# x in rows of 2 KB, no two-column Sin, and the first conditioning weights issued by ScalarE in a queue of its own

## The chip, the cores and the metric

The kernel runs on the 8 cores of one Trainium2 chip, each core with two of the 16 batch elements and no traffic between them. The time is device microseconds of the slowest of the eight cores. Before the change three runs gave 169.33 us in the median (168.7 to 170.56). The profiled execution took 169.76 us; the hardware profile of its slowest core spans 168.0 us of that.

## The reference

Four layers run one after the other on x (16 x 256 tokens x 256, f32), all conditioned on one vector `cond` (16 x 256).

```python
# layer 0: adaptive layer norm, an S5 state-space layer, then an MLP
mod = t @ Wm + bm                     # shift_a, scale_a, gate_a, shift_ff, scale_ff, gate_ff
y_mod = _ln(y) * (1 + scale_a[:, None]) + shift_a[:, None]
Lam_bar = exp(Lam * exp(log_step))    # complex: a decay and a rotation for each of 64 states
Bu = einsum('bld,pd->blp', y_mod, B_bar)
xs = scan of (Lam_bar, Bu) over the 256 tokens
y = y + gate_a * (2 * (xs @ C.T).real + D_diag * y_mod)
h = gelu(y_norm_modulated @ W1 + b1);  y = y + gate_ff * (h @ W2 + b2)
# layer 1: graph attention over 20 nodes, 16 heads, two directions, mask and label bias
# layer 2: silu(t) @ ada_w modulates two gated MLPs (256 and 512 wide)
# layer 3: FiLM (cond @ w + b) around RMS norm, self-attention over 256 tokens, an MLP 1024 wide
```

What matters here: the first matmul on tokens needs three things. They are the normed x, the first slice of the modulation (`shift_a`, `scale_a`: cond times 256 x 512 weights), and the state matrix `s5_b`. The rotation of the states needs one sine table.

## The kernel before

Each engine has its program written out by hand; semaphores are the only thing that ties them together. Tokens lie on the partitions, two tiles of 128 for each batch element, so X is four tiles of 128 x 256. Weights come through SyncE's queue into their places, or into a ring of four buffers from which ScalarE makes a high part and GpSimd the rest (a matmul in f32r runs three times on such parts).

The start is what the change touches.

- **SyncE** issues every load, in one queue: `cols` (per-partition constants, cond among them), the two halves of X (two token tiles each), `wmod_a` (the weights of shift_a and scale_a, 512 KB), `s5_b`, the first ring piece, `wmod_r`, and so on. X is read with tokens taken as "(t p)", so each partition gets its two tiles as two rows of 1 KB.
- **GpSimd** starts with a memset of `quiet` (zeros) and six more, then diagonals and masks, then the power that gives 1/std for each batch element.
- **TensorE** waits for `quiet` and runs 14 matmuls on it (`first_warm`), whose result nobody reads. Then come `mod_rows_a` (L896: cond times `wmod_a`), 7 more matmuls on zeros, the transposes of the first normed tile (`transposes`, L882), 3 on zeros, `mod_columns("a")` (L932), the second tile, 3 on zeros, and `s5_in_mm` (L973), the first matmul on modulated tokens. The order is fixed: nothing can pass what stands ahead.
- **VectorE** runs the S5 constants in a chain of small operations, with `norm_stats` of the first two tiles between them, then 1/std's inputs, the normed tiles `xn` and the rotation tables.
- **ScalarE** loads its function table, then dt = exp(log_step) as soon as `cols` is there, mag, the sine table's Sin (`s5_trig`), the copy of the modulation row out of PSUM (`mod_rows("a")`, L580), sig = exp(-cond) and a Sin over two columns whose result `early_sin` nobody reads (`cond_exp`), and then the modulation of the tokens (`s5_modulate`, L606).

Of the kernel before, what the change touches and what calls it, by code (L numbers as in the profile page):

```python
# [15 lines left out]
ACT = mybir.ActivationFunctionType  # L16
# [7 lines left out]
P = 128  # L24
BATCH = 16
B = BATCH // CORES
NTOK = 256
T = NTOK // P
NT = B * T
D = 256  # L30
# [81 lines left out]
def build_program(nc, A, out):  # L112
    with ExitStack() as ctx:
        def sb(name, shape, dt=F32):
            return ctx.enter_context(nc.sbuf_tensor(name, shape, dt))

        def sem(name):
            return ctx.enter_context(nc.semaphore(name))
# [5 lines left out]
        X = sb("X", [P, NT, D])  # L124
# [3 lines left out]
        cols = sb("cols", [P, NCOLS])  # L128
# [19 lines left out]
        mag = sb("mag", [P, 1])  # L148
        lam_sq = sb("lam_sq", [P, 1])
        lam_inv = sb("lam_inv", [P, 2])  # L150
        early_sin = sb("early_sin", [P, 2])
        theta = sb("theta", [P, 2])
        theta_k = sb("theta_k", [P, 2])
        kappa = sb("kappa", [P, 10])
# [36 lines left out]
        def place(name, shape, dt, at):  # L191
            return nc.alloc_sbuf_tensor_at(name, shape, dt, offset=at)
# [11 lines left out]
        def group_weights(i, at_):  # L204
            name, _, wide, quads = MOD_GROUPS[i]
            return place(f"wmod_{name}", [P, K, quads * wide * P], F32, at_)

        wmod_a = group_weights(GROUP["a"], region_at["gat"])
# [5 lines left out]
        adj = [place(f"adj{b}", [P, 4 * NONGT, LABELS], I32, adj_at + 4 * b * 4 * NONGT * LABELS) for b in range(B)]  # L214
# [57 lines left out]
        def col(name, n=0):  # L272
            return cols[:, COLS[name][0] + n:COLS[name][0] + n + 1]

        def const(name):
            return cols[:, COLS[name][0]:COLS[name][0] + COLS[name][1]]
# [5 lines left out]
        def w2(part, n, m):  # L282
# [4 lines left out]
        L = {n: sem(f"loaded_{n}") for n in ("small", "x0", "x1", "s5_b", "s5_c", "wmod_a", "wmod_r",  # L287
                                             "bias", "wmod_2", "wmod_3", "w_qpart", "w_gat", "w_att", "adj")}
# [5 lines left out]
        angle_ready, trig_ready, quiet_ready = sem("angle_ready"), sem("trig_ready"), sem("quiet_ready")  # L294
# [88 lines left out]
        @block.sync  # L383
        def _(sp):
            def load(dst, src, s):
                sp.dma_start(dst, src).then_inc(s, 16)

            def load_piece(i):
                if i >= RING:
                    sp.wait_ge(w_lo_ready, i - RING + 1)  # L390
                load(w_ring[:, i % RING, 0:PIECES[i][2]], A[f"piece{i}"], piece_loaded[i % RING])

            def load_bias():
                sp.wait_ge(bias_zeros, 1)
                load(bias_raw[0:QUAD, :, :], A["bias"], L["bias"])

            def load_adj(b):
                load(adj[b][:, :, :].rearrange("p g l -> p (g l)"), A["adj"][b], L["adj"])

            def store(i):  # L400
                sp.wait_ge(x_ready["ff3"], i + 1)
                sp.dma_start(ov[:, i:i + 1, :], X[:, i:i + 1, :]).then_inc(stored, 16)

            xv = A["x"].rearrange("b (t p) d -> p (b t) d", p=P)
            ov = out.rearrange("b (t p) d -> p (b t) d", p=P)
            load(cols[:, :], A["cols"], L["small"])
            load(X[:, 0:T, :], xv[:, 0:T, :], L["x0"])
            load(X[:, T:NT, :], xv[:, T:NT, :], L["x1"])
            load(wmod_a[:, :, :], A["wmod_a"], L["wmod_a"])
            load(s5_b[:, :, :, :], A["s5_b"], L["s5_b"])  # L410
            load_piece(0)
            load(wmod_r[:, :, :], A["wmod_r"], L["wmod_r"])
            load_bias()
            load(s5_c[:, :, :], A["s5_c"], L["s5_c"])
            load_piece(3)
            load_piece(1)
            load_piece(2)
            load_piece(4)
            load(wmod_3[:, :, :], A["wmod_3"], L["wmod_3"])
            load(wmod_2[:, :, :], A["wmod_2"], L["wmod_2"])  # L420
            load(w_qpart[:, :, :], A["w_qpart"], L["w_qpart"])
            load_adj(0)
            load(w_gat_k[:, :, :], A["w_gat_k"], L["w_gat"])
            load_adj(1)
            load_piece(5)
            load_piece(6)
            load_piece(7)
            load_piece(10)
            load_piece(9)
            load_piece(8)  # L430
            load_piece(11)
            load(w_vproj[:, :, :], A["w_vproj"], L["w_att"])
            load_piece(12)
            load_piece(14)
            load_piece(13)
            store(0)
            store(1)
            store(2)
            store(3)
            sp.wait_ge(stored, 16 * NT)  # L440
# [83 lines left out]

        @block.scalar
        def _(act):
            def s5_scalars():
                act.wait_ge(L["small"], 16)
                act.activation(dt_[:, :], col("log_step"), ACT.Exp).then_inc(dt_ready, 1)

            def s5_magnitude():
                act.wait_ge(lam_ready, 1)
                act.activation(mag[:, :], lam_dt[:, :], ACT.Exp).then_inc(mag_ready, 1)

            def cond_exp():
                act.wait_ge(L["small"], 16)
                act.activation(sig[:, :, :], cond[:, :, :], ACT.Exp, scale=-1.0).then_inc(silu_ready, 1)
                act.activation(early_sin[:, :], const("levels"), ACT.Sin, scale=0.0625)

            def s5_trig():  # L540
                act.wait_ge(angle_ready, 4)
# [34 lines left out]
            def mod_rows(name):  # L576
                i = GROUP[name]
                _, _, wide, quads = MOD_GROUPS[i]
                act.wait_ge(mod_row_psum, i + 1)
                act.activation(mod_row[0:QUAD * quads, 0:wide * P], mod_bank(i)[0:QUAD * quads, 0:wide * P], ACT.Copy)\  # L580
                   .then_inc(mod_row_ready, 1)
# [99 lines left out]
            def att_exp(b):  # L681
                act.wait_ge(at_["nmax"], b + 1)
                for t in range(T):
                    act.activation(hT[:, b, t, :], PS[2 + b][:, t * NTOK:(t + 1) * NTOK], ACT.Exp,
                                   bias=nmax[:, b, t:t + 1], scale=D ** -0.5, accum_out=asum[:, b, t:t + 1])\
                        .then_inc(at_["exp_done"], 1)

            s5_scalars()
            s5_magnitude()
            s5_trig()  # L690
            mod_rows("a")
            cond_exp()
            s5_modulate(0, 0)
            s5_modulate(0, 1)
# [145 lines left out]
        def _(pe):  # L840
# [45 lines left out]
            def mod_rows(name, w, c):  # L886

                i = GROUP[name]
                _, _, wide, quads = MOD_GROUPS[i]
                if i:  # L890
                    pe.wait_ge(mod_ready, i)
                if i == GROUP["2"]:
                    pe.wait_ge(h_lo_ready, K)
                for k in range(K):
                    for q in range(quads):
                        mm = pe.matmul(mod_bank(i)[QUAD * q:QUAD * (q + 1), 0:wide * P], c[:, k, :],  # L896
                                       w[:, k, q * wide * P:(q + 1) * wide * P], start=(k == 0), stop=(k == K - 1),
                                       tile_position=(0, QUAD * q), skip_group_check=True)
                mm.then_inc(mod_row_psum, 1)
# [23 lines left out]
            def mod_columns(name):  # L923

                i = GROUP[name]
                _, _, wide, quads = MOD_GROUPS[i]
                pe.wait_ge(mod_row_ready, i + 1)
                if i == 0:
                    pe.wait_ge(consts_done, 4)
                n = QUAD * quads  # L930
                for j in range(wide):
                    tr = pe.transpose(mod_bank(i)[:, j * P:j * P + n], mod_row[0:n, j * P:(j + 1) * P], ident[0:n, 0:n])  # L932
                tr.then_inc(mod_psum, 1)
# [1336 lines left out]
def lay_out(inputs):  # L2270

    g = {k: np.asarray(v) for k, v in inputs.items()}
# [73 lines left out]
    adj = np.ascontiguousarray(np.stack([d0, d1], 1).transpose(0, 3, 1, 2, 4, 5)).reshape(BATCH, P, -1)  # L2346
    own = []
    for core in range(CORES):
        mine = slice(B * core, B * (core + 1))
        mine_cols = cols_.copy()  # L2350
        mine_cols[:, 0:K * QUAD] = np.tile(g["cond_1024"][mine].T.reshape(K, P, B).transpose(1, 0, 2),
                                           (1, 1, QUAD // B)).reshape(P, -1)
        own.append({"x": np.ascontiguousarray(g["x"][mine]), "adj": np.ascontiguousarray(adj[mine]), "cols": mine_cols})
    return a, own


# [13 lines left out]
```

## Time and profile before

| | |
|---|---|
| three runs | 169.33 us median, 168.7 to 170.56 |
| the profiled execution | 169.76 us, of which its slowest core spans 168.0 us |
| outside the span | 1.76 us |
| spans of the eight cores | 166.4 to 168.0 us |
| TensorE busy | 154.4 us (92%) |
| VectorE busy | 118.9 us (71%) |
| ScalarE busy | 108.3 us (64%) |
| GpSimd busy | 53.3 us (32%) |
| moved by DMA | 16.48 MB |

Read it from the top: the metric is the slowest core, so the spans of all cores come first, with the TensorE clock that each was granted. [...]

### The profile page before, as it was taken

How to read it: one execution, taken by the hardware profiler on the slowest of the kernel's cores; microseconds unless marked ns; L12 is line 12 of the kernel's file. 1: busy time of each engine (PE TensorE's matmuls, PEld its weight loads, DVE VectorE, ACT ScalarE, POOL GpSimd, SP SyncE). 2: the span in 40 equal slices, each digit the busy share in tenths (PEclk: the TensorE clock that was granted, in tenths of full speed). 3: DMA queues.
4: the chain of work that ended last, by engine and by line, in shares of the span. 5: the costliest groups of instructions: out<-in, count | busy, mean ns of one | idle time of the engine just before them, and what ended most of it. 6: DMA issues, size and time to landing. Idle time of an engine off the chain costs nothing.

```text
span 168.0 us, 3306 instructions; the slowest of 8 cores (166.4 to 168.0 us)
## 1 busy us (share of the span) xinstructions
PE 154.4 (92%) x1169; PEld 136.4 (81%) x1169; DVE 118.9 (71%) x312; ACT 108.3 (64%) x228; POOL 53.3 (32%) x48
## 2 busy tenths in 40 slices
PE   6579999799999999998998999999889899999993
PEld 2134697587998999996997897999779798999992
DVE  2895778585856979799997458868776677733162
ACT  3345568576867846657185775896749639983840
POOL 8022500896370041972916571010110010600000
PEclk9956999999999999999999999999999999999999
DMA  5899979999002705327000000000000000000012
GB/s 106 220 310 305 320 204 298 304 337 345 13 0 82 296 0 166 105 109 250 0 4 0 0 0 4 0 2 4 0 2 0 0 4 0 0 0 4 0 35 94
DMA packets 5071, 16.48 MB, mean 98 GB/s; under 512 B 544, under 2 KB 1696, under 8 KB 4672
## 3 DMA queue, kind: packets, MB, share of 16 engines
q1 hardware_dynamic: 5056, 16.27, 30.4%
q8 instruction: 10, 0.16, 0.4%
q14 instruction: 5, 0.04, 0.1%
HBM read 15.74 MB, written 0.52 MB: 97 GB/s over the span
## 4 chain that ended last, share of the span: by engine, by line
PE 69%; DVE 19%; DMA 4%; issue 3%; POOL 2%; ACT 1%; SPq 1%; DVEq 0%; ACTq 0%
PE bank L1067 19%; PE bank L1033 19%; PE bank L861 6%; DMA wmod_a<-in_wmod_a 4%; PE bank L882 4%; PE bank L896 3%; PE bank L864 3%; PE bank L870 3%; PE bank L973 2%; PE bank L846 2%; DVE gat_sco L1992 2%; DVE gat_sco L2007 2%; DVE ssum L2014 2%; PE bank L1204 2%; DVE smax L2001 1%
## 5 line engine op out<-in xcount | busy, mean ns | idle before, releaser
L475 POOL TENSOR_TENSOR w_lo_ff<-w_ring,w_hi_ff 128x1024 fp32r<-128x1024 f32 x10 | 24.5, 2465 | 17.1 <-ACT w_hi_ff L574 14.9
L482 POOL TENSOR_TENSOR rstd<-var_eps,half_neg 128x2 f32<-128x2 f32 x12 | 9.0, 753 | 54.0 <-DVE var_eps L1633 28.0
L628 ACT ACTIVATE g_hi<-bank,cols 128x256 fp32r<-128x256 f32 x44 | 18.5, 480 | 11.5 <-PE bank L1033 11.5
L1067 PE MATMUL bank<-w_hi_ff,g_hi 128*128 128x256 f32 x80 | 21.2, 293 | 0.0
L1067 PE MATMUL bank<-w_lo_ff,g_hi 128*128 128x256 f32 x80 | 20.4, 281 | 0.0
L1841 DVE TENSOR_TENSOR g_lo<-bank,g_hi 128x512 fp32r<-128x512 f32 x22 | 14.9, 687 | 4.8 <-ACT bank L636 4.6
L636 ACT ACTIVATE bank<-bank,cols 128x256 f32<-128x256 f32 x44 | 18.0, 461 | 0.0
L1067 PEld LDWEIGHTS bank<-w_hi_ff,g_hi 128*128 128x128 f32 x80 | 15.1, 189 | 0.4
L1033 PE MATMUL bank<-h_hi,w_hi_ff 128*128 128x256 f32 x80 | 14.5, 285 | 0.9 <-ACT h_hi L613 0.7
L1067 PEld LDWEIGHTS bank<-w_lo_ff,g_hi 128*128 128x128 f32 x80 | 15.2, 190 | 0.0
L1033 PE MATMUL bank<-h_hi,w_lo_ff 128*128 128x256 f32 x80 | 14.9, 281 | 0.0
L613 ACT ACTIVATE h_hi<-bank,MH,MS 128x256 fp32r<-128x256 f32 x20 | 10.6, 563 | 5.7 <-PE bank L882 5.6
L870 PE MATMUL bank<-quiet 128*128 128x512 bf16 x34 | 12.8, 513 | 1.4 <-POOL quiet L446 1.4
L1033 PE MATMUL bank<-h_lo,w_hi_ff 128*128 128x256 f32 x80 | 14.0, 284 | 0.0
L1067 PE MATMUL bank<-w_hi_ff,g_lo 128*128 128x256 f32 x80 | 13.9, 284 | 0.0
L1033 PEld LDWEIGHTS bank<-h_hi,w_hi_ff 128*128 128x128 f32 x80 | 11.5, 188 | 1.4 <-issue 1.3
L1033 PEld LDWEIGHTS bank<-h_hi,w_lo_ff 128*128 128x128 f32 x80 | 11.7, 188 | 0.2 <-issue 0.2
L1033 PEld LDWEIGHTS bank<-h_lo,w_hi_ff 128*128 128x128 f32 x80 | 11.2, 188 | 0.8 <-issue 0.6
L1067 PEld LDWEIGHTS bank<-w_hi_ff,g_lo 128*128 128x128 f32 x80 | 11.3, 189 | 0.0
L1834 DVE TENSOR_TENSOR h_lo<-bank,h_hi 128x512 fp32r<-128x512 f32 x10 | 6.9, 689 | 5.6 <-ACT bank L613 5.6
L574 ACT ACTIVATE w_hi_ff<-w_ring 128x1024 fp32r<-128x1024 f32 x10 | 10.4, 1054 | 0.0
L613 ACT ACTIVATE bank<-bank,MH,MS 128x256 f32<-128x256 f32 x20 | 10.3, 542 | 0.0
(246 smaller groups left out, 400.2 us busy)
## 6 DMA issues: line engine op xcount, KB each, us to landing
w_ring<-in_piece SPq DMA_DIRECT2D x14, 512.0 KB, 6.0
wmod_r<-in_wmod_r SPq DMA_DIRECT2D x1, 1536.0 KB, 13.5
wmod<-in_wmod SPq DMA_DIRECT2D x1, 1536.0 KB, 12.8
wmod<-in_wmod SPq DMA_DIRECT2D x1, 1024.0 KB, 8.8
adj<-in_adj SPq DMA_DIRECT2D x2, 440.0 KB, 14.4
X<-in_x SPq DMA_DIRECT2D x2, 256.0 KB, 4.6
wmod_a<-in_wmod_a SPq DMA_DIRECT2D x1, 512.0 KB, 7.2
w_gat_k<-in_w_gat_k SPq DMA_DIRECT2D x1, 512.0 KB, 14.6
```

The lines of the kernel that those rows point to most:

```text
L475: pool.tensor_tensor(piece(w_lo, i), w_ring[:, i % RING, 0:PIECES[i][2]], piece(w_hi, i), ALU.subtract).then_inc(w_lo_ready, 1)
L482: pool.tensor_tensor(rstd[:, own], var_eps[:, own], half_neg[:, :], ALU.pow).then_inc(rstd_ready, 1)
L574: act.activation(piece(w_hi, i), w_ring[:, i % RING, 0:PIECES[i][2]], ACT.Copy).then_inc(w_hi_ready, 1)
L613: act.activation(to, XT[b][:, k * NTOK:(k + 1) * NTOK], ACT.Identity, bias=MH[:, j, k, b:b + 1], scale=MS[:, j, k, b:b + 1]).then_inc(read ...
L628: act.activation(g_hi[b][:, 2 * j + i, :], bank[:, i * NTOK:(i + 1) * NTOK], MLPS[n][1], bias=col(f"{n}_b1", 2 * j + i)).then_inc(g_hi_rea ...
L636: act.activation(bank[:, i * NTOK:(i + 1) * NTOK], bank[:, i * NTOK:(i + 1) * NTOK], MLPS[n][1], bias=col(f"{n}_b1", 2 * j + i)).then_inc( ...
L861: pe.matmul(dst, *p(*part_), start=(start and i == 0 and part_ == parts_[0]), stop=False)
L870: pe.matmul(dst, quiet[:, 0:P], quiet[:, :], start=True, stop=True)
L1033: mm = pe.matmul(dst, w1(w, n, k, m), h[:, b, k, :], skip_group_check=True, start=(part_ == "hi" and m % 2 == 0 and k == 0), stop=(last an ...
L1067: mm = pe.matmul(out_of(n, T * b + t), g[b][:, m, t * P:(t + 1) * P], w2(w, n, m), start=False, skip_group_check=True, stop=(last and m == ...
L1834: dve.tensor_tensor(h_lo[:, b, :, :].rearrange("p k n -> p (k n)"), XT[b][:, :], h_hi[:, b, :, :].rearrange("p k n -> p (k n)"), ALU.subtr ...
L1841: dve.tensor_tensor(g_lo[b][:, 2 * j:2 * j + 2, :].rearrange("p m n -> p (m n)"), PS[2 + u % HBANKS][:, :], g_hi[b][:, 2 * j:2 * j + 2, :] ...
```

## The change

X is laid out ahead of the launch with the partition first and the two tiles of a batch element behind it, so that a partition's two tiles are one row of 2 KB. `early_sin` and its activation go. The load of `wmod_a` leaves SyncE's queue and becomes the first instruction of ScalarE, behind a wait for `quiet_ready`, which GpSimd's first memset raises.

```diff
@@ block.sync
-            xv = A["x"].rearrange("b (t p) d -> p (b t) d", p=P)
             ov = out.rearrange("b (t p) d -> p (b t) d", p=P)
             load(cols[:, :], A["cols"], L["small"])
-            load(X[:, 0:T, :], xv[:, 0:T, :], L["x0"])
-            load(X[:, T:NT, :], xv[:, T:NT, :], L["x1"])
-            load(wmod_a[:, :, :], A["wmod_a"], L["wmod_a"])
+            load(X[:, 0:T, :], A["x"][0], L["x0"])
+            load(X[:, T:NT, :], A["x"][1], L["x1"])
             load(s5_b[:, :, :, :], A["s5_b"], L["s5_b"])
@@ block.scalar
+            def load_first_weights():
+                act.wait_ge(quiet_ready, 1)
+                act.dma_start(wmod_a[:, :, :], A["wmod_a"]).then_inc(L["wmod_a"], 16)
@@ cond_exp
                 act.activation(sig[:, :, :], cond[:, :, :], ACT.Exp, scale=-1.0).then_inc(silu_ready, 1)
-                act.activation(early_sin[:, :], const("levels"), ACT.Sin, scale=0.0625)
@@ ScalarE's order
+            load_first_weights()
             s5_scalars()
             s5_magnitude()
@@ lay_out
-        own.append({"x": np.ascontiguousarray(g["x"][mine]), "adj": ...
+        tok = np.reshape(g["x"][mine], (B, T, P, D)).transpose(0, 2, 1, 3)
+        own.append({"x": np.ascontiguousarray(tok), "adj": ...
```

ScalarE's instructions from its start to the first modulation of tokens, as the difference of the two programs (`dt` is exp(log_step), `sig` is exp(-cond)):

```order
-L525 UNCONDITIONAL_BRANCH [waits barrier_Pool_Activation_PE_DVE_SP_release]
-L529 ACT_TABLE_LOAD
-L529 ACTIVATE dt<-cols 128x1 [waits loaded_small]
-L533 ACTIVATE mag<-lam_dt 128x1 [waits lam_ready]
+L522 UNCONDITIONAL_BRANCH [waits barrier_Pool_Activation_PE_DVE_SP_release]
+L526 DMA wmod_a<-in_wmod_a 128x1024 [waits quiet_ready]
+L530 ACT_TABLE_LOAD
+L530 ACTIVATE dt<-cols 128x1 [waits loaded_small]
+L534 ACTIVATE mag<-lam_dt 128x1 [waits lam_ready]
```

The DMA and its wait stand ahead of the table load and of dt. Further down the same queue, behind the copy of the modulation row:

```order
 L580 ACTIVATE mod_row<-bank 128x128 [waits mod_row_psum]
-L537 ACT_TABLE_LOAD
-L537 ACTIVATE sig<-cols 128x64 [waits loaded_small]
 L538 ACT_TABLE_LOAD
-L538 ACTIVATE early_sin<-cols 128x2
+L538 ACTIVATE sig<-cols 128x64 [waits loaded_small]
 L606 ACTIVATE hT<-bank,MH,MS 128x256 [waits mod_ready,xT_psum] x2
```

Two instructions are gone, the Sin and the table load that it needed. SyncE's queue at its start, before:

```order
L386 DMA cols<-in_cols 128x190
L386 DMA X<-in_x 128x2x256 x2
L386 DMA wmod_a<-in_wmod_a 128x1024
L386 DMA s_1_b<-in_s_b 128x512
L386 DMA w_ring<-in_piece 128x1024
L386 DMA wmod_r<-in_wmod_r 128x3072
```

and now:

```order
L385 DMA cols<-in_cols 128x190
L385 DMA X<-in_x 128x512 x2
L385 DMA s_1_b<-in_s_b 128x512
L385 DMA w_ring<-in_piece 128x1024
L385 DMA wmod_r<-in_wmod_r 128x3072
```

`wmod_a` has left it, so `s5_b` and all that follow are issued one place earlier. TensorE, VectorE and GpSimd have the same instructions in the same order.

## Rows read from the trace of the kernel before

**Rows 1.** Spans of cores 1, 3 and 5 and their mean granted TensorE clock.

```profile
core 1: 168.0 us, clock 0.980
core 3: 166.4 us, clock 1.000
core 5: 167.1 us, clock 0.990
```

**Rows 2.** Chain of waits, core 1, in order of time: start us, us, what.

```profile
2.21 7.22 DMA wmod_a<-in_wmod_a
...
10.65 3.10 PE bank L870 x7
...
15.37 0.12 PE bank L932
...
16.62 1.97 PE bank L973 x8
```

**Rows 3.** TensorE's timeline, core 3: start us, us, instructions [idle before, releaser].

```profile
1.38 5.60 PE L870 MATMUL bank<-quiet 128*128 128x512 bf16 x14 [1.38 <-POOL quiet L446]
8.54 0.64 PE L896 MATMUL bank<-wmod_a,cols 128*32 128x128 f32 x16 [1.56 <-DMA wmod_a<-in_wmod_a]
9.12 1.68 PE L870 MATMUL bank<-quiet 128*128 128x512 bf16 x7
12.13 0.44 PE L882 MATMUL bank<-ident,xn 128*128 128x128 f32 x2 [1.32 <-DVE xn L1634]
...
13.05 0.27 PE L932 MATMUL bank<-ident,mod_row 128*128 128x128 f32 x1
...
15.02 1.97 PE L973 MATMUL bank<-hT,s_b 128*128 128x256 f32 x8 [0.83 <-ACT hT L606]
```

**Rows 4.** The same view, core 1.

```profile
9.56 1.08 PE L896 MATMUL bank<-wmod_a,cols 128*32 128x128 f32 x16 [3.26 <-DMA wmod_a<-in_wmod_a]
```

**Rows 5.** The same view, core 5.

```profile
9.52 0.64 PE L896 MATMUL bank<-wmod_a,cols 128*32 128x128 f32 x16 [2.10 <-DMA wmod_a<-in_wmod_a]
...
15.58 1.97 PE L973 MATMUL bank<-hT,s_b 128*128 128x256 f32 x8 [0.28 <-ACT hT L606]
```

**Rows 6.** The same view, core 4.

```profile
12.41 0.44 PE L882 MATMUL bank<-ident,xn 128*128 128x128 f32 x2 [1.09 <-DVE xn L1634]
```

**Rows 7.** Stretches of core 1: busy time by engine, then PEclk, DMA share, GB/s.

```profile
5.00:6.00 1.00, 1.00 (x6) 0.39 (x4) 0.86 (x5) 0.53 (x1) 0.00 (x0) 1.00 0.83 122
8.00:9.00 1.00, 0.00 (x0) 0.00 (x0) 0.89 (x6) 0.00 (x0) 0.00 (x0) 0.67 0.85 268
9.00:10.00 1.00, 0.43 (x10) 0.47 (x13) 0.93 (x5) 0.00 (x0) 0.27 (x1) 0.50 1.21 326
...
15.00:16.00 1.00, 1.00 (x8) 0.56 (x6) 0.41 (x3) 0.09 (x1) 0.00 (x0) 0.92 0.80 266
```

**Rows 8.** A stretch of core 5, the same view.

```profile
10.50:11.00 0.50, 0.50 (x3) 0.19 (x2) 0.47 (x3) 0.49 (x1) 0.50 (x1) 0.58 0.79 254
```

**Rows 9.** VectorE's timeline, core 1.

```profile
3.81 0.18 DVE L1659 TENSOR_TENSOR lam_dt<-cols,dt 128x1 f32<-128x1 f32 x1
...
6.06 0.43 DVE L1800 BATCH_NORM_STATS2 stats<-X 128x6 f32<-128x256 f32 x1
...
11.66 0.41 DVE L1634 TENSOR_SCALAR xn<-X,mv,rstd 128x256 f32<-128x256 f32 x1
```

**Rows 10.** ScalarE's timeline, core 1.

```profile
2.89 0.20 ACT L529 ACTIVATE dt<-cols 128x1 f32<-128x1 f32 x1 [0.81 <-DMA cols<-in_cols]
...
12.57 1.28 ACT L538 ACT_TABLE_LOAD   x1
...
15.91 1.02 ACT L606 ACTIVATE hT<-bank,MH,MS 128x256 f32<-128x256 f32 x2 [1.85 <-DVE MS L1637]
```

**Rows 11.** SyncE's queue, core 1: issue of X's two transfers.

```profile
1.24 0.93 SPq L386 DMA_DIRECT2D X<-in_x  x2
```

**Rows 12.** Tile X, core 1: issue to landing of its two transfers.

```profile
DMA to landing us min/median/max: 3.9/4.6/5.3
```

More of the change, by code:

```diff
@@ L150, in build_program @@
         lam_inv = sb("lam_inv", [P, 2])
-        early_sin = sb("early_sin", [P, 2])
         theta = sb("theta", [P, 2])
@@ L2352, in lay_out @@
                                            (1, 1, QUAD // B)).reshape(P, -1)
-        own.append({"x": np.ascontiguousarray(g["x"][mine]), "adj": np.ascontiguousarray(adj[mine]), "cols": mine_cols})
+        tok = np.reshape(g["x"][mine], (B, T, P, D)).transpose(0, 2, 1, 3)
+        own.append({"x": np.ascontiguousarray(tok), "adj": np.ascontiguousarray(adj[mine]), "cols": mine_cols})
     return a, own
```

## The prediction

> **What bounds the kernel now.** I read four things in this order. First the spans of all cores, since the slowest is the metric: core 1 needs 168.0 us, core 3 only 166.4, core 5 167.1 [rows 1]. Then TensorE's timeline in each, up to the first matmul on modulated tokens (L973). It starts at 16.62 us in core 1 [rows 2], at 15.02 in core 3 [rows 3] and at 15.58 in core 5 [rows 5]. Span less start is 151.38, 151.38 and 151.52 us: after L973 all cores take the same time, and what they differ in is made before it. So the time of a run is the latest start of L973 over eight cores, plus 151.4, plus the 1.76 us outside the span (169.76 less 168.0). This sum is made against the profiled 169.76; the median shown is 169.33, 0.4 less.
>
> Third, what makes the start late. In core 1 the chain of waits goes through the load of `wmod_a`, issued at 2.21 and landed 7.22 later, at 9.43 [rows 2]. [...]
>
> Fourth, the floor. Core 3 is not waiting for `wmod_a` in the end. Its transposes wait for `xn`, which VectorE makes at the end of a chain that begins with `cols` and leaves it no gap, at 11.66 us [rows 9]. The transposes start at 12.13 in core 3 and at 12.41 in core 4 [rows 3, 6], where the chain runs 0.28 later. L932 starts 0.92 behind them, and L973 waits 0.83 us for ScalarE's `hT` [rows 3]. Nothing in the change touches this chain, so 15.02 and, in the later cores, 15.3 are the earliest starts: 15.3 + 151.4 + 1.76 = 168.5 us is about the best a run can give, 168.2 if every core were like core 3.
>
> **The change part by part.**
>
> *The Sin of two columns and its table load.* The load took 1.28 us, from 12.57 to 13.85 in core 1, and the activation about as little as dt's 0.20. ScalarE then stood idle for 1.85 us before `hT`, waiting for VectorE [rows 10]. The removal is worth 0: the cover is the wait for the modulation. If that cover went, at most 1.5 us would be at stake, but the modulation can't come before the floor above.
>
> *`wmod_a` on ScalarE.* `quiet` is ready at 1.38 us at the latest, when TensorE starts on it [rows 3]. The issue moves from 2.21 to about 1.4, 0.8 us earlier. Landing: at least 0.8 earlier if the DMA engines share out the same bytes, 8.6 us; at the most it flows alone at the 326 GB/s of 9 to 10 us [rows 7], 512 KB in 1.6 us behind the roughly 2.1 us that `cols` needs from issue to its reader (0.81 to 2.89, [rows 10] for the reader, the issue being 0.43 ahead of X's), so 5.1 us. I take 7.4: the 0.8 us, and 1.2 us from X (next part).
>
> *X in rows of 2 KB.* While X flows the core moves 122 GB/s at a DMA share of 0.83; with rows of 4 KB it moves 268 at 0.85 [rows 7]. The 512 KB of X stand for about 3.4 us of transfer at 150 GB/s. Rows of 2 KB are between the two; 230 GB/s would take 2.2 us, 1.2 less. Bounds: 0 and 1.8.
>
> *What ScalarE's table load and dt now wait for.* The load starts at about 1.4 + 0.46 (X's two issues take 0.93 [rows 11]) = 1.86 instead of 0.8 and ends at 3.14, so dt runs at 3.14 instead of 2.89 [rows 10] and is done at 3.34. VectorE's first reader of dt starts at 3.81, directly behind other work [rows 9]. That work covers it with 0.4 us to spare: cost 0. If the issue took 1 us on ScalarE, 0.1 us would show.
>
> *SyncE's later loads* come 0.46 us earlier each. No matmul in the rows waits for them: worth 0.
>
> *What the earlier landing does.* TensorE's 14 first matmuls end at 6.3 (core 1: 9.56 less 3.26) to 7.4 (core 5: 9.52 less 2.10) [rows 4, 5]. With `wmod_a` there at 7.4, L896 and the seven matmuls are through 2.26 us later (core 3: 8.54 to 10.80 [rows 3]), at 9.7. `xn` does not come earlier, so now TensorE stands idle from 9.7 to 12.13 or 12.41: 2.4 to 2.7 us in one piece. The idle time has not gone. It has moved from ahead of L896 to behind it. Core 5 fell after 2.10 us of it, core 3 did not after 1.56 and 1.32, so I expect the fall in most cores, but late in this gap.
>
> Price in the slowest core, where `xn` allows 12.41: transposes and three matmuls on zeros take at most 2 x 0.92 = 1.84 at half the clock, L932 at 14.2. From there, L932, two transposes and three on zeros take 1.14 at the full clock (13.05 to 15.02 less 0.83 [rows 3]) and up to 2.28 at half, unless the clock comes back on the way. The other path, L932 to L973 through VectorE and ScalarE, takes 1.25 (15.37 to 16.62 [rows 2]) and gives 15.5. Between 15.5 and 16.5 I take 16.0.
>
> **Sum.** 16.0 instead of 16.62 is 0.6 less: 169.76 - 0.6 = 169.2 us, or 16.0 + 151.4 + 1.76 = 169.2. Against the median of 169.33 that is no change.
>
> **The rivals.**
>
> 1. *The idle stays in two pieces and no core falls.* If `wmod_a` lands at 8.6, TensorE idles 1.2 to 2.3 us before L896 and 1.3 or so before `xn`, which is core 3's pattern. Starts 15.02 to 15.3: 168.2 to 168.5 us. [...] Against it: X's cheaper rows. [...]
>
> 2. *The fall comes as late as L973.* Then the matmuls at L973 take 3.94 us instead of 1.97, and what follows is slow too. Core 1's lower level lasted almost 7 us, core 5's left 15.58 untouched. At half speed for 3.4 us, 1.7 us are lost: 15.3 + 1.7 = 17.0, or 170.2 us. This is what a gap that ends at 12.4 could do, if the clock answers a microsecond behind.
>
> 3. *The first half of X comes late, slower than before.* VectorE takes its first X statistics at 6.06, without a gap [rows 9], and X is issued at 1.24 and, half of 0.93 later, at 1.71 [rows 11]; of 3.9 and 5.3 us to landing [rows 12] only 3.9 fits, so the first half is there at 5.14: 0.9 us of slack. Now `wmod_a`'s 512 KB start beside it. If they go wholly ahead, at 268 GB/s, X is late by 1.9 less 0.9 less the 0.7 that its longer rows save: 0.3 us, and 1.0 if these save nothing. Every later step of VectorE moves with it. On top of the start at 16.0 that is 169.5 to 170.2, on top of rival 2 up to 171.2. It decides from the point where X lands behind 6.06. [...]
>
> 4. *The change doesn't land the load earlier at all.* Then the time stays at 169.3 to 169.8.
>
> **Chances and numbers.** Forecast (168.8 to 169.5) 0.40; rival 1 0.22; rival 2 (169.6 to 170.4) 0.18; rival 3 (169.5 to 171.2) 0.14; rival 4 0.06. The predicted time is 169.2. The range is 168.3 to 170.6: from just under the floor to rival 2 with some of rival 3. One per cent, 1.7 us, is about what a measurement of this kernel can tell from no change. Faster than 167.6 lies under the floor in every case; 0.05 for a floor that moves. Slower than 171.0 takes rivals 2 and 3 together, or a core that starts late for all of these: 0.09. The rest, 0.86, is within 1%.
>
> **What would show it.** Right: L896 starts directly behind the 14 matmuls or below 8 us; a gap of over 2 us before the first transposes, with their wait on `xn` in all cores; granted clock 0.5 behind 10 us in several of them; L973 between 15.3 and 16.1; 151.4 us from there to the end. Wrong: transposes of the first tile earlier than 12.1, a gap in VectorE's timeline ahead of the X statistics, dt's reader waiting, or a length behind L973 other than 151.4.

## The result, and the profile after

The kernel now takes 171.75 us (median of 11 runs), the one before 169.73 us (median of 11). The ratio is 1.0124, with an interval of 1.0096 to 1.0153: slower by 1.2%. The forecast was 169.2, in a range up to 170.6, with 0.09 for slower by over 1%. It was wrong. In some executions of every kernel here the cores of a die run at a lower granted clock (mostly a mean of 0.81 to 0.85 in the lowest core) and the time is mostly 6 to 9% longer: the ratios and intervals leave these out, the medians hold them (for the kernel with the filled gap below, the median is 176.06 us for that reason).

The profiled execution took 171.24 us, 1.74 of it outside the span. Spans and granted clocks, to be read against [rows 1]:

```profile
core 1: 169.5 us, clock 0.980
...
core 3: 168.1 us, clock 1.000
...
core 5: 168.9 us, clock 0.989
core 6: 168.6 us, clock 1.000
```

Core 3 never loses the clock, as before, and yet it needs 1.7 us more than its 166.4. So a slower TensorE is not all of it. VectorE's timeline shows what else there is (start us, us, instruction, [idle before, releaser]), in core 1:

```profile
7.36 0.43 DVE L1801 BATCH_NORM_STATS2 stats<-X 128x6 f32<-128x256 f32 x1 [0.80 <-DMA X<-in_x]
...
12.97 0.41 DVE L1635 TENSOR_SCALAR xn<-X,mv,rstd 128x256 f32<-128x256 f32 x1
```

and in core 5:

```profile
7.77 0.43 DVE L1801 BATCH_NORM_STATS2 stats<-X 128x6 f32<-128x256 f32 x1 [1.74 <-DMA X<-in_x]
```

Before, the first statistics stood at 6.06 with no gap [rows 9]. Now they wait for X in seven of eight cores, by 0.46 to 1.74 us (core 0 has no gap), and start at 6.07 to 8.16. `xn` moves with them: 12.97 in core 1, where core 1 had it at 11.66. Of these 1.3 us the gap is 0.80; the other 0.5 stands at the head of the same timeline, where the first instruction waits for `cols` until 3.34 (before, 2.89) and the first reader of dt comes at 4.37 (3.81 in [rows 9]).

TensorE's timeline in core 1, up to the first matmul on modulated tokens (L974, which was L973):

```profile
1.38 5.31 PE L871 MATMUL bank<-quiet 128*128 128x512 bf16 x14 [1.38 <-POOL quiet L443]
7.89 0.64 PE L897 MATMUL bank<-wmod_a,cols 128*32 128x128 f32 x16 [1.19 <-DMA wmod_a<-in_wmod_a]
8.47 1.69 PE L871 MATMUL bank<-quiet 128*128 128x512 bf16 x7
13.44 0.69 PE L883 MATMUL bank<-ident,xn 128*128 128x128 f32 x2 [3.28 <-DVE xn L1635]
13.92 1.48 PE L871 MATMUL bank<-quiet 128*128 128x512 bf16 x3
15.20 0.42 PE L933 MATMUL bank<-ident,mod_row 128*128 128x128 f32 x1
...
17.12 3.00 PE L974 MATMUL bank<-hT,s_b 128*128 128x256 f32 x8
```

The same places in core 3:

```profile
8.19 0.64 PE L897 MATMUL bank<-wmod_a,cols 128*32 128x128 f32 x16 [1.73 <-DMA wmod_a<-in_wmod_a]
...
13.71 0.44 PE L883 MATMUL bank<-ident,xn 128*128 128x128 f32 x2 [3.26 <-DVE xn L1635]
...
16.61 1.97 PE L974 MATMUL bank<-hT,s_b 128*128 128x256 f32 x8 [0.83 <-ACT hT L606]
```

Against [rows 3, 4]: `wmod_a` is there 1.67 us earlier in core 1 (7.89, was 9.56) and 0.35 earlier in core 3 (8.19, was 8.54). The idle time stands behind it now, 3.28 and 3.26 us in one piece in front of the transposes. In core 1 it costs the clock, and late. In the stretches of core 1 (busy time by engine, then PEclk, DMA share, GB/s) the fall is within 12 to 13 us, and the stretch from 18 to 19, which holds L974, has a mean of 0.50:

```profile
12.00:13.00 1.00, 0.00 (x0) 0.00 (x0) 0.96 (x4) 0.00 (x0) 0.11 (x1) 0.77 1.03 295
...
18.00:19.00 1.00, 1.00 (x4) 0.81 (x3) 0.00 (x0) 0.45 (x3) 0.88 (x1) 0.50 1.04 365
```

So L974's eight matmuls take 3.00 us, not the 1.97 of [rows 2] and of core 3. Core 1's time adds up from there: it starts L974 at 17.12, and span less start is 152.4, which is 151.4 and the 1.0 lost in L974 itself. 17.12 + 152.4 + 1.74 = 171.2. The chain of waits in core 1 begins (start us, us, what):

```profile
1.24 6.03 DMA X<-in_x
...
17.32 2.80 PE bank L974 x8
```

At its head stood `wmod_a` [rows 2]. Now it is X, whose first half lands 6.03 us after its issue. Only 3.9 of the landing times before fitted it [rows 12].

### The profile page after: what moved, and what is told of

Read it like the earlier page. It is cut to its first block, busy times and chain, and to the rows that moved or that the text cites. A ratio compares the mean times of both kernels' runs of the same rounds, so it can differ in the third digit from the quotient of the medians.

```text
span 169.5 us, 3304 instructions; the slowest of 8 cores (167.1 to 169.5 us)
## 1 busy us (share of the span) xinstructions
PE 154.9 (91%) x1169; PEld 137.0 (81%) x1169; DVE 118.1 (70%) x312; ACT 106.8 (63%) x226; POOL 52.9 (31%) x48
## 4 chain that ended last, share of the span: by engine, by line
PE 67%; DVE 22%; DMA 4%; issue 3%; POOL 2%; ACT 1%; SPq 0%; DVEq 0%
PE bank L1068 19%; PE bank L1034 18%; PE bank L862 6%; PE bank L883 4%; DMA X<-in_x 4%; PE bank L865 3%; PE bank L974 3%; PE bank L897 3%; PE bank L847 2%; DVE stats L1801 2%; DVE gat_sco L1993 2%; DVE gat_sco L2008 2%; PE bank L871 2%; DVE ssum L2015 2%; PE bank L1205 2%
## 5 line engine op out<-in xcount | busy, mean ns | idle before, releaser
L1034 PE MATMUL bank<-h_hi,w_hi_ff 128*128 128x256 f32 x80 | 14.5, 285 | 0.9 <-ACT h_hi L613 0.7
L883 PE MATMUL bank<-ident,xn 128*128 128x128 f32 x48 | 8.8, 296 | 3.8 <-DVE xn L1635 3.6
L883 PEld LDWEIGHTS bank<-ident,xn 128*128 128x128 f32 x48 | 5.6, 148 | 6.5 <-DVE xn L1635 4.7
```

Of the source, the lines that this page charges most:

```text
L883: tr = pe.transpose(XT[b][:, k * NTOK + t * P:k * NTOK + (t + 1) * P], xn[:, i, k * P:(k + 1) * P], ident[:, :])
L1034: mm = pe.matmul(dst, w1(w, n, k, m), h[:, b, k, :], skip_group_check=True, start=(part_ == "hi" and m % 2 == 0 and k == 0), stop=(last an ...
```

## The experiments

My theory after the result (A): `wmod_a` in a queue of its own takes transfer time from the first half of X, which SyncE's queue had served first; VectorE waits, and the late gap takes the clock on top. Theory B: the late clock fall alone makes the time, and X would be late anyway. Theory C: the Sin, or dt behind a longer queue on ScalarE.

**One part at a time, on the kernel before.** The queue alone, with X in its old rows of 1 KB (`load_first_weights` is the change's, on ScalarE behind the wait for `quiet`):

```
-            load(wmod_a[:, :, :], A["wmod_a"], L["wmod_a"])
...
+            load_first_weights()
             s5_scalars()
```

> The kernel before, with only one part of the change: wmod_a is issued by ScalarE behind the wait for quiet. X keeps its rows of 1 KB and the two-column Sin stays. Theory A (wmod_a in a second queue delays the first half of X): VectorE stands idle 0.5 to 1.7 us ahead of its first X statistics in most cores, the latest L973 (on modulated tokens) starts at 17 us or later, 171 to 172 us. Theory B (the rows of 2 KB are what made X late): no gap ahead of the statistics, 169 to 170 us. Theory C (dt came late behind the issue): a gap ahead of lam_dt in VectorE.

172.63 us against 168.95, ratio 1.0204 [1.0167, 1.0240]: more than the whole change costs, and above the 171 to 172 that I expected. VectorE's timeline, core 1:

```profile
9.30 0.43 DVE L1804 BATCH_NORM_STATS2 stats<-X 128x6 f32<-128x256 f32 x1 [3.27 <-DMA X<-in_x]
```

and TensorE's, core 1:

```profile
15.37 0.69 PE L886 MATMUL bank<-ident,xn 128*128 128x128 f32 x2 [5.12 <-DVE xn L1638]
```

The first statistics wait 2.07 to 3.27 us for X in five cores, 0.76 to 1.16 in three; I had expected 0.5 to 1.7. With X's rows of 1 KB the wait is up to 3.27 us, with the 2 KB of the change it was up to 1.74. The rows alone, with x laid out for them ahead of the launch as in the change:

```
-            load(X[:, 0:T, :], xv[:, 0:T, :], L["x0"])
-            load(X[:, T:NT, :], xv[:, T:NT, :], L["x1"])
+            load(X[:, 0:T, :], A["x"][0], L["x0"])
+            load(X[:, T:NT, :], A["x"][1], L["x1"])
```

> The kernel before, with X in rows of 2 KB and nothing else. Theory A: X lands no later than before, the statistics start without a gap, wmod_a lands up to 1 us earlier than the 8.5 to 9.5 us of before, 168.7 to 169.7 us. Theory B: the first half of X lands later than 5.5 us, a gap ahead of the statistics, 171 us or more.

169.43 against 168.95, ratio 1.0012 [0.9988, 1.0036]: nothing. VectorE has no gap, L895 starts at 8.51 to 9.29 (8.54 to 9.56 in [rows 3 to 5]). TensorE in core 5:

```profile
8.59 0.64 PE L895 MATMUL bank<-wmod_a,cols 128*32 128x128 f32 x16 [2.57 <-DMA wmod_a<-in_wmod_a]
```

Alone the longer rows are worth nothing that shows. Beside the second queue, and with the Sin gone, the cost goes from 1.0204 to the 1.0124 of the whole change. A part of this difference is the base, whose median was 168.95 here and 169.73 there; the profiled executions took 172.92 and 171.24. The Sin alone:

```
-                act.activation(early_sin[:, :], const("levels"), ACT.Sin, scale=0.0625)
```

> The kernel before without the Sin of two columns and its table load, nothing else. All theories: ScalarE waits 1.5 us longer for the modulation and nothing else moves; 169.7 us, the ratio to before within 0.3%.

169.85, ratio 1.0034 [1.0005, 1.0063]. The traces show nothing that moved, and the kernel before itself had medians of 168.95 to 170.33 from one comparison to the next. The point estimate misses what I expected by a hair. The executions behind the ratios say where it sits. Of this kernel's nine, three had no core with a mean clock of 0.98 and took 168.81 to 168.88; six had one and took 169.63 to 170.05. Of the kernel before in the same comparison, 14 of 17 had none, at 168.49 to 169.03, and three had one, at 169.60 to 169.84. So the time with the clock kept is the same, and a core fell more often. Whether that is chance or the Sin's doing is not shown; it is at most half of what is to be explained. Theory C finds no support in any timeline: in the changed kernel dt is done at 3.54 in core 1, and its reader at 4.37 stands directly behind other work.

The same count explains much of the drift of the base: in the comparison with the median of 170.33, 11 of 17 executions of the kernel before had a core at 0.98.

**The queue undone, the rest kept.** `wmod_a` back in SyncE's queue, between the halves of X:

```
             load(X[:, 0:T, :], A["x"][0], L["x0"])
+            load(wmod_a[:, :, :], A["wmod_a"], L["wmod_a"])
             load(X[:, T:NT, :], A["x"][1], L["x1"])
...
-            load_first_weights()
```

> The changed kernel with wmod_a back in SyncE's queue, between the two halves of X. Theory A (in one queue the order is kept, so the first half of X is served first): no gap ahead of the first statistics, wmod_a lands at 7.3 to 8.5 us, X's second half in time for 10.3; the latest L973 at 15.3 to 16.2, 168.5 to 169.5 us. If bytes in flight alone delay X, whatever their queue: a gap of 0.3 us or more, over 170 us.

169.96 against 170.33 (I had expected 168.5 to 169.5; the profiled execution took 169.26), ratio 0.9987 [0.9960, 1.0015]. The loss is gone, and L893, which waits for `wmod_a`, starts as early as in the change, at 7.3 to 8.7 us, without a gap on VectorE. So an early load and X in time went together here in one queue. What stays is the late gap and the clock in three cores (means of 0.989, 0.990 and 0.989 in cores 2, 4 and 7), here TensorE in core 2:

```profile
15.03 2.74 PE L970 MATMUL bank<-hT,s_b 128*128 128x256 f32 x8
```

It costs less here, since it starts at 15.03 and not at 17. Theory B falls with this run as the whole cause: a late gap, of 1.84 to 2.82 us here and 2.33 to 3.61 in the changed kernel, without a late X is no loss. What the clock adds to a late X is measured below.

**Who gives way to whom.** The change with `wmod_a` in rows of 1 KB instead of 4 KB, still in its own queue (and laid out for that ahead of the launch):

```
-                act.dma_start(wmod_a[:, :, :], A["wmod_a"]) ...
+                act.dma_start(wmod_a[:, :, :].rearrange("p k (c f) -> p (k c) f", c=2), A["wmod_a"].rearrange("c p f -> p c f")) ...
```

> The changed kernel, still with wmod_a in ScalarE's own queue at 1.4 us, but laid out so that each descriptor moves 1 KB instead of 4 KB (same 512 KB). [...]

170.92 against 170.33, ratio 1.0050 [1.0031, 1.0069]. I had expected a gap below 0.3 us in most cores, `wmod_a` later than 8 us, and 169.5 to 170.5 us, if the transfer time went by rows, which was my assumption; 171 to 172 if row length counted for nothing. The waits turned round as expected, the time lies 0.4 us above the 170.5 that I allowed. The gap on VectorE is there in one core only, core 1:

```profile
7.04 0.43 DVE L1801 BATCH_NORM_STATS2 stats<-X 128x6 f32<-128x256 f32 x1 [0.48 <-DMA X<-in_x]
```

and now `wmod_a` is late, 8.4 to 9.1 us from issue, with TensorE at half the clock when it comes in six cores; core 0:

```profile
10.54 1.08 PE L897 MATMUL bank<-wmod_a,cols 128*32 128x128 f32 x16 [3.62 <-DMA wmod_a<-in_wmod_a]
```

With four points there is an order. X's rows against `wmod_a`'s, 1 to 4: gap up to 3.27; 2 to 4: up to 1.74 (1.91 in the kernel with the filled gap below); 2 to 1: up to 0.48; all loads in one queue: none in six kernels, 0.16 in one core of a seventh (the one with 20 first matmuls, below). In these runs VectorE waited longest where X's rows were the shortest against `wmod_a`'s, and `wmod_a` took 5.5 to 7.6 us from its issue with rows of 4 KB, 8.4 to 9.1 with rows of 1 KB. The profile counts ScalarE's queue (q10: packets, MB, share) in the changed kernel and in this one:

```profile
q10 hardware_dynamic: 144, 0.52, 1.0%
q10 hardware_dynamic: 528, 0.52, 1.3%
```

That is 16 more than the load's 128 rows of 4 KB and its 512 rows of 1 KB, so a packet here is about a row. How the transfer time was shared out between the two queues was not measured. Whether `wmod_a` in short rows gives way to X or would have been slower by itself, these runs do not separate.

Then the change with the issue put off until the first half of X has landed:

```
-                act.wait_ge(quiet_ready, 1)
+                act.wait_ge(L["x0"], 16)
...
-            load_first_weights()
             s5_scalars()
             s5_magnitude()
+            load_first_weights()
```

> The changed kernel, but ScalarE issues wmod_a only when the first half of X has landed (behind dt and mag in ScalarE's order). Theory A: X's first half lands at 5 to 5.6 us as before, no gap ahead of the statistics; wmod_a lands at 8 to 9.5; 169 to 170 us. Theory B: X is late all the same, 171 us. Theory C: dt is in time in all cores, and if dt had been the cause 169 to 170 us with the gap at lam_dt gone.

177.20, ratio 1.0485 [1.0452, 1.0517]. A clear miss: I had expected 169 to 170. X was in time, but `wmod_a` took 10.4 to 12.6 us from issue; the chain of waits in core 0:

```profile
1.24 3.80 DMA X<-in_x
5.06 11.19 DMA wmod_a<-in_wmod_a
16.38 1.08 PE bank L897 x16
```

By then `s5_b`, the first piece and `wmod_r`'s 1.5 MB in rows of 12 KB stand in SyncE's queue. A second queue was no way past this backlog here. To see whether the long rows do it, `wmod_r` went in rows of 4 KB (laid out for that ahead of the launch), all else as in the last:

```
-            load(wmod_r[:, :, :], A["wmod_r"], L["wmod_r"])
+            load(wmod_r[:, :, :].rearrange("p k n -> p (k n)").rearrange("p (c f) -> p c f", c=3),
+                 A["wmod_r"].rearrange("c p f -> p c f"), L["wmod_r"])
```

> The kernel of e4 (wmod_a issued on ScalarE's queue only when the first half of X has landed), with one edit: wmod_r in SyncE's queue is laid out in rows of 4 KB instead of 12 KB, same bytes. In e4 wmod_a took 10.9 to 12.6 us from issue to landing. [...]

176.38 against 169.12, ratio 1.0413 [1.0351, 1.0475]; `wmod_a` takes 9.1 to 10.0 us, for instance in core 0's chain of waits:

```profile
5.54 9.16 DMA wmod_a<-in_wmod_a
```

The sign is right, the size far off: I had expected 4.5 to 7, and 169.5 to 173 us for the time, from the same assumption, which no run shows; 11 to 12.6 and 177 in the other case. By the difference of the two ranges, 10.4 to 12.6 and 9.1 to 10.0, row length has a part of roughly 1 to 3 us in this delay, an estimate. What else keeps the late queue so slow was not found.

**The clock.** The change with ten more matmuls on zeros in the gap, `keep_warm(PS[2][:, :], 13)` for 3:

> The changed kernel with ten more matmuls on zeros behind L896, in the gap in which TensorE waits for xn (2.1 us of them at the full clock). Theory A, with the late fall of the clock as its second part: X is as late as before the edit, but the granted clock stays at 1.0 in all cores behind 12 us, and the first matmul on tokens takes 1.97 us everywhere; 0.4 to 1.0 us less than the changed kernel's 171.75 us, 170.7 to 171.3. Rival (the clock's fall costs nothing because other waits cover it): 171.5 to 172 us.

Ratio 1.0053 [1.0021, 1.0085], profiled execution 170.94 us. L974 takes 1.96 or 1.97 us in all eight cores. TensorE in core 2:

```profile
9.14 3.84 PE L871 MATMUL bank<-quiet 128*128 128x512 bf16 x17
14.40 0.44 PE L883 MATMUL bank<-ident,xn 128*128 128x128 f32 x2 [1.42 <-DVE xn L1635]
...
17.30 1.97 PE L974 MATMUL bank<-hT,s_b 128*128 128x256 f32 x8 [0.83 <-ACT hT L606]
```

The gap is filled and the clock is kept at L974 (core 4 is low for a while earlier, at 0.50 from 10 to 12 us, and its 17 matmuls on zeros take 5.21 us, not 3.84). But the transposes still come at 14.40, because VectorE waits 1.65 us for X in this core. So the 1.24% have two parts, the clock and X waiting at full clock. By the ratios they are about 0.7 (1.0124 less 1.0053) and 0.5. But the two ratios come from different comparisons, with medians of 169.73 and 170.33 for the kernel before, and the profiled times, 171.24 and 170.94, are only 0.3 us apart. That both parts are there is shown, how large each is only roughly.

Lastly three versions that put the idle time of TensorE to rights without the second queue. The kernel before with `first_warm(20)` for 14:

> The kernel before with 20 instead of 14 matmuls on zeros ahead of L896, so that TensorE is busy until 7.6 to 8.7 us while wmod_a lands at 8.5 to 9.5. Theory (the fall of the clock in the idle time ahead of L896 is what makes the slow cores of the kernel before slow): idle below 1.9 us in all cores, no fall, all spans 166.4 to 166.9 us, 168.3 to 168.8 us, 0.5% less than before. Rival (the clock is not what differs): no change.

169.10 against 170.33, ratio 0.9948 [0.9919, 0.9977]. (Two cores still idle 2.17 us, more than the 1.9 that I expected at most.) All cores at 1.000, spans 166.5 to 166.9: the floor of the prediction. Core 7:

```profile
1.38 5.80 PE L870 MATMUL bank<-quiet 128*128 128x512 bf16 x20 [1.38 <-POOL quiet L446]
9.35 0.64 PE L896 MATMUL bank<-wmod_a,cols 128*32 128x128 f32 x16 [2.17 <-DMA wmod_a<-in_wmod_a]
...
12.39 0.44 PE L882 MATMUL bank<-ident,xn 128*128 128x128 f32 x2 [0.77 <-DVE xn L1634]
```

`wmod_a` between the halves of X, with `first_warm(20)` and `keep_warm(PS[2][:, :], 7)`:

> A candidate: e6 (one queue, wmod_a between the halves of X) with 20 matmuls on zeros ahead of L896 and 7 instead of 3 behind it. Theory: no gap ahead of the statistics and no idle time above 1.8 us on TensorE, granted clock 1.0 in all cores; spans 166.4 to 166.9 us, 168.3 to 168.9 us, the floor that cols sets. Where the 20 matmuls run at the lower clock they end at 9.9 us and may push the first transposes by some tenths.

168.69 against 169.12, ratio 0.9967 [0.9941, 0.9993], spans 166.3 to 166.9. The latest start of L970 in any core is core 5's 15.56:

```profile
7.68 0.64 PE L893 MATMUL bank<-wmod_a,cols 128*32 128x128 f32 x16 [0.37 <-DMA wmod_a<-in_wmod_a]
...
12.67 0.44 PE L879 MATMUL bank<-ident,xn 128*128 128x128 f32 x2 [1.86 <-DVE xn L1631]
...
15.56 1.97 PE L970 MATMUL bank<-hT,s_b 128*128 128x256 f32 x8 [0.84 <-ACT hT L603]
```

And X in rows of 2 KB, no Sin, `wmod_a` behind X in SyncE's queue, `first_warm(20)`:

> A second candidate: X in rows of 2 KB and no two-column Sin, wmod_a in SyncE's queue behind both halves of X as before the change, 20 matmuls on zeros ahead of L896 (the edit of e8). Theory: as e8, 168.3 to 168.9 us, since wmod_a's earlier landing has nothing to release while xn sets the floor; the rows and the Sin add under 0.2%.

168.95 against 169.12, ratio 0.9979 [0.9946, 1.0012], spans 166.3 to 166.8. All three end at the same floor, which is `xn`. The first two beat the kernel before by 0.3 to 0.5%, and so the changed one. How much they gain depends on how often the kernel before lost the clock: a core at 0.98 in 11 of 17 executions where the ratio is 0.9948, in 5 of 19 where it is 0.9967 and 0.9979. Where `wmod_a` stands in the one queue makes no difference that shows in these two (168.69 and 168.95 us), with every core at 0.997 or above in the profiled executions.

## Why the prediction was wrong

**What bounds the kernel: right.** The latest start of L973 plus 151.4 plus what lies outside holds in all cores that keep the clock there: 168.1 less 16.61 is 151.5 in core 3, 168.6 less 17.14 is 151.5 in core 6. Where the clock is down in L974 it is 151.9 to 152.4 (cores 0, 5 and 1). The forecast named no such case; rival 2 did.

**`wmod_a`'s landing: nearly right.** Predicted 7.4; L897 starts, behind its landing, at 7.6 to 8.4 in seven cores and at 6.99 in core 2. The saving of 1.2 us by X's cheaper rows was too large: alone, they moved L895 by a few tenths (8.51 to 9.29, where it was 8.54 to 9.56). It was worked out from 122 GB/s "while X flows", which is one stretch, from 5 to 6 us; from 2 to 5 us the same core moved 193, 201 and 164.

**The idle moves behind L896: right.** Predicted 2.4 to 2.7 us in one piece in front of the transposes, measured 2.33 to 3.61. The excess is the delay of `xn`.

**The clock falls in most cores, late: right in where, too low in price.** What a fall is, the kernel before shows in core 1, within 3.26 us without work [rows 4]: PEclk has a mean of 0.67 from 8 to 9 us and of 0.50 from 9 to 10, and is up again within 15 to 16 (0.92) [rows 7]. L896 took 1.08 us there and the seven matmuls behind it 3.10; in core 3, whose mean was 1.000, they took 0.64 and 1.68 [rows 1 to 4]. In core 5 the fall came within 10.5 to 11 (0.58) [rows 8]. Now five of eight fell (means of 0.980 to 0.990): core 1, for one, in 12 to 13 us (0.77), but core 5 only in the stretch from 14 to 15 (mean 0.94), when its gap had ended at 13.84 and TensorE was busy again. That is later than the forecast, which had the fall inside the gap. L933 came at 15.20 in core 1, 1.76 behind the transposes; up to 1.84 was allowed. But the forecast had the clock back by L973, and let rival 2 take the other case with 0.18. It was that case: eight matmuls of L974 took 3.00 us in core 1 where the forecast had 1.97.

**X's delay priced at nothing: this is the step that failed.** The forecast had X's first half inside 0.9 us of slack, and said that nothing in the change touches the chain from `cols` to `xn`. Measured, it landed 6.03 us after issue in core 1, 2.1 more than the 3.9 assumed, and VectorE waited up to 1.74 us in other cores. Rival 3 had the mechanism, at 0.14, and with a price of 0.3 to 1.0 that was too small. Its upper end let `wmod_a` flow wholly ahead at 268 GB/s and nothing else beside it. That rate was read at 8 to 9 us; where X and `wmod_a` flow the core moved less. The stretches from 3 to 5 us in core 1, before:

```profile
3.00:4.00 1.00, 1.00 (x4) 0.39 (x3) 0.86 (x7) 0.10 (x1) 0.93 (x4) 1.00 1.27 201
4.00:5.00 1.00, 1.00 (x4) 0.38 (x3) 0.83 (x6) 0.96 (x2) 0.29 (x2) 1.00 0.61 164
```

and after:

```profile
3.00:4.00 1.00, 1.00 (x4) 0.38 (x3) 0.58 (x3) 0.25 (x2) 0.93 (x4) 1.00 1.03 66
4.00:5.00 1.00, 1.00 (x4) 0.38 (x3) 0.87 (x6) 0.42 (x2) 0.29 (x2) 1.00 0.60 188
```

Why core 1 moved less still after the change is open. Cores 3, 4 and 6 did so, too (core 3: 88 and 106 GB/s, from 193 and 164); cores 0, 2, 5 and 7 moved more than before.

In the change, the loads behind X in SyncE's queue were issued 0.46 earlier and beside a transfer already under way; I costed that at 0 since no matmul waits for them. Whether these took a part of X's time, too, no run here separates. `cols` is touched as well, a little: the first reader of dt, averaged over the cores, comes at 4.24 to 4.38 us in the four kernels whose second queue starts at 1.4 us (the changed one, the queue alone, the rows of 1 KB, the filled gap), and at 3.94 to 4.20 in the nine others.

**The sum.** In core 1 the transposes start at 13.44 instead of 12.41, 1.03 late; with the slow way behind them L974 starts at 17.12 instead of 16.0, and takes 1.03 more. 169.2 + 1.1 + 1.0 = 171.3. Rivals 2 and 3 together were priced at up to 171.2 and given a part of 0.09. They are not independent, which the chances missed: a late X made the same gap longer (2.33 to 3.61 us, against 1.84 to 2.82 with X in time and all loads in one queue) and later, and where the clock fell there, the fall came closer to L974. Their joint case deserved more than a product of small chances.

**Sin and dt: right as far as the timelines go.** dt runs at 3.34 in core 1, and 3.81 was the time that mattered. The Sin's removal shows in no timeline; why a core lost the clock more often in its run (0.3%) is open. *Rival 1* is refuted for this change (five cores fell). The run of the queue alone shows what else went with the second queue: VectorE waited 0.76 to 3.27 us for X, and a load that had been first was first no longer.

## What to carry to other kernels

A load moved to a second queue did not only start earlier here, it took transfer time from what the first queue was serving: X's first half landed 6.03 us after its issue in core 1, where it had been 3.9. Before doing it, write down for each load in flight who waits for it, with how much slack, and how long its rows are; here the load served first had the least slack and the shorter rows. If an order is wanted, one queue kept it here: `wmod_a` between the halves of X came as early as in its own queue (its first matmuls at 7.3 to 8.7 us) and cost nothing (ratio 0.9987). And where two rivals lengthen the same gap, price them as one case.

## What the runs showed of the hardware

- How long X took beside a second queue went with the row lengths: beside a 512 KB load in rows of 4 KB VectorE waited for it 0.76 to 3.27 us with rows of 1 KB, 0 to 1.91 with rows of 2 KB (two kernels); with X in rows of 2 KB and the other load in rows of 1 KB, 0 to 0.48.
- A 512 KB load issued in a second queue at 4.2 to 6.3 us beside a backlog of long rows took 10.4 to 12.6 us, while its core moved 163 to 388 GB/s, taken over stretches of 2 us from 4 to 16 us. Issued at 1.36, in the three kernels with its rows of 4 KB, it took 5.5 to 7.6.
- The length of TensorE's idle time alone did not decide whether its clock fell: 3.28 us in front of the transposes lost it in core 1, 3.26 in core 3 did not (its mean stays 1.000), nor did 3.59 in core 6. Before, 2.10 did in core 5 (0.58 from 10.5 to 11) [rows 5, 8], while 2.17 in core 7 of the kernel with 20 first matmuls did not. Nor did the fall always come inside the gap: in core 5 of the changed kernel the gap ended at 13.84 and the clock was still at 1.00 from 14.5 to 14.75 (0.76 in the next quarter of a us).
